# Turning the routed tiles by DMA transpose instead of on TensorE, with the last layer two tiles behind

## The diff under test

The gathered rows `xg`, their turned form `xgT`, the hidden rows `hr` and their turned form `hT` move to parts of `xT` that the shared network has finished with, each four deep. SyncE turns both by `dma_start_transpose`, the rows of tile n+2 ahead of the hidden rows of tile n; the transposes on TensorE and the copies on ScalarE are gone, and so are the clearing writes of GpSimd, with four gathers now issued at the start. The order on TensorE becomes h(n), y(n-2), with the last layer's results in four banks of PSUM. The weights of the last layer and the adds to the output follow one tile later than before.

```diff
-        xgT = [xc[:, 5*DM+i*512:5*DM+(i+1)*512].bitcast(BF16) for i in range(2)]
...
-        hT = [hb[:, i*DM:(i+1)*DM] for i in range(2)]
-        xg = [xc[:, 4*DM+i*512:4*DM+(i+1)*512].bitcast(BF16) for i in range(2)]
-        xg += [hb[:, (2+i)*DM:(3+i)*DM] for i in range(2)]
+        sel = [sb(f"sel{i}", [128, DM], BF16) for i in range(2)]
...
-        htb = rt[:].bitcast(BF16)
+        PYR = PY + [rt[:], ptb[:].bitcast(F32)]
...
+        xg = [xT_v[:, i, 0:DM] for i in range(4)]
+        xgT = [xT_v[:, i, DM:2*DM].rearrange("p (c t) -> p c t", c=KC) for i in range(4)]
+        hr = [xT_v[:, 4 + i, 0:DM] for i in range(4)]
+        hT = [xT_v[:, 4 + i, DM:2*DM].rearrange("p (c t) -> p c t", c=KC) for i in range(4)]
...
+                def turn_rows(n):
+                    i, k = n % 4, n // 4
+                    y.wait_ge(s_xg[i], 16 * (k + 1))
+                    if n >= 4:
+                        y.wait_ge(t_h3, U_R0 + 2 * (n - 3))
+                    y.dma_start_transpose(out=xgT[i], in_=xg[i]).then_inc(s_xgT[i], 16)
+
+                def turn_hidden(n):
+                    i = n % 4
+                    y.wait_ge(s_hb, U_R0 + 2 * (n + 1))
+                    if n >= 4:
+                        y.wait_ge(t_y, Y_R0 + 2 * (n - 3))
+                    y.dma_start_transpose(out=hT[i], in_=hr[i]).then_inc(s_hT[i], 16)
+
+                turn_rows(0)
+                turn_rows(1)
+                for n in range(NR):
+                    if n + 2 < NR:
+                        turn_rows(n + 2)
+                    turn_hidden(n)
...
                 def rows(n):
                     if n >= 4:
-                        g.wait_ge(t_xtr, n - 3)
+                        g.wait_ge(s_xgT[n % 4], 16 * (n // 4))
...
-                rows(0)
-                rows(1)
+                for n in range(4):
+                    rows(n)
...
-                    if n > 0 and nxt(n - 1) is not None:
-                        g.wait_ge(t_y, Y_R0 + 2 * n)
-                        weights(nxt(n - 1), 2)
+                    if n > 1 and nxt(n - 2) is not None:
+                        g.wait_ge(t_y, Y_R0 + 2 * (n - 1))
+                        weights(nxt(n - 2), 2)
...
-                    if n > 1:
-                        add_rows(n - 2)
+                    if n > 2:
+                        add_rows(n - 3)
...
-                row_transposes(0)
                 for n in range(NR):
                     routed_h(n)
-                    if n + 1 < NR:
-                        row_transposes(n + 1)
-                    if n > 0:
-                        routed_y(n - 1)
-                    hidden_transposes(n)
+                    if n >= 2:
+                        routed_y(n - 2)
+                routed_y(NR - 2)
                 routed_y(NR - 1)
...
                 for n in range(NR):
                     silu(U_R0 + 2 * n)
                     silu(U_R0 + 2 * n + 1)
-                    if n + 1 < NR:
-                        row_evict(n + 1)
-                    hidden_evict(n)
```

More of the change, by code:

```diff
@@ L168, in build_program @@
         h1s = [sb(f"h1s{i}", [128, SUB], F32) for i in range(2)]
-        hT = [hb[:, i*DM:(i+1)*DM] for i in range(2)]
-        xg = [xc[:, 4*DM+i*512:4*DM+(i+1)*512].bitcast(BF16) for i in range(2)]
-        xg += [hb[:, (2+i)*DM:(3+i)*DM] for i in range(2)]
+        sel = [sb(f"sel{i}", [128, DM], BF16) for i in range(2)]
         yo = xo
-        hr = [sb(f"hr{i}", [128, DM], BF16) for i in range(2)]
         PH0 = ps("PH0", [128, SUB], F32)
@@ L195, in build_program @@
         iota = cbf[:, 384:512]
-        selA = [hr[i][:].rearrange("p (m r) -> p m r", m=8) for i in range(2)]
+        selA = [sel[i][:].rearrange("p (m r) -> p m r", m=8) for i in range(2)]
         selB = [xT_v[:, g, 0:8*NV*NR].rearrange("p (m k j) -> p m k j", m=8, k=NV)
                 for g in range(8)]
+        xg = [xT_v[:, i, 0:DM] for i in range(4)]
+        xgT = [xT_v[:, i, DM:2*DM].rearrange("p (c t) -> p c t", c=KC) for i in range(4)]
+        hr = [xT_v[:, 4 + i, 0:DM] for i in range(4)]
+        hT = [xT_v[:, 4 + i, DM:2*DM].rearrange("p (c t) -> p c t", c=KC) for i in range(4)]
         lists = rt[:, 0:NV*NR].rearrange("p (k j) -> p k j", k=NV)
@@ L235, in build_program @@
         s_yst = sem("s_yst")
+        s_xgT = [sem(f"s_xgT{i}") for i in range(4)]
+        s_hT = [sem(f"s_hT{i}") for i in range(4)]
         s_xo = [sem(f"s_xo{i}") for i in range(4)]
@@ L249, in build_program @@
         s_aself, s_rstd = sem("s_aself"), sem("s_rstd")
-        s_hT, t_htr = sem("s_hT"), sem("t_htr")
-        s_sig, s_silu, s_xgt = sem("s_sig"), sem("s_silu"), sem("s_xgt")
+        s_sig, s_silu = sem("s_sig"), sem("s_silu")
         t_tr, t_q, t_gq, t_k, t_gk = (sem("t_tr"), sem("t_q"), sem("t_gq"), sem("t_k"),
@@ L255, in build_program @@
         t_wvr, t_r, t_g, t_pos = sem("t_wvr"), sem("t_r"), sem("t_g"), sem("t_pos")
-        t_h1, t_h3, t_y, t_xtr = sem("t_h1"), sem("t_h3"), sem("t_y"), sem("t_xtr")
-        g_xg = sem("g_xg")
+        t_h1, t_h3, t_y = sem("t_h1"), sem("t_h3"), sem("t_y")
         with nc.Block() as block:
@@ L418, in _ @@
                     g.wait_ge(s_ln2st[p], 16 * (NT // 2))
-                for p in range(2):
-                    g.memset(xg[p], 0.0).then_inc(g_xg, 1)
-                g.wait_ge(g_xg, 2)
                 g.wait_ge(s_ent, 1)
-                rows(0)
-                rows(1)
+                for n in range(4):
+                    rows(n)
                 g.wait_ge(t_h1, U_R0)
@@ L430, in _ @@
                 weights(NRB, 2)
[L431 to L435, removed]
                 def nxt(n):
@@ L448, in _ @@
                         weights(nxt(n), 1)
-                    if n > 0 and nxt(n - 1) is not None:
-                        g.wait_ge(t_y, Y_R0 + 2 * n)
-                        weights(nxt(n - 1), 2)
-                    if n == 1:
+                    if n > 1 and nxt(n - 2) is not None:
+                        g.wait_ge(t_y, Y_R0 + 2 * (n - 1))
+                        weights(nxt(n - 2), 2)
+                    if n == 2:
                         for tt in range(4):
                             g.wait_ge(s_xost[tt], 16 * NSUB)
-                    if n > 1:
-                        add_rows(n - 2)
-                add_rows(NR - 2)
-                add_rows(NR - 1)
+                    if n > 2:
+                        add_rows(n - 3)
+                for n in range(NR - 3, NR):
+                    add_rows(n)
                 g.wait_ge(s_yst, 16 * NR)
@@ L647, in _ @@
                             list_sums(SUM_Y[n, k])
-                def row_transposes(n):
-                    t.wait_ge(s_xg[n % 4], 16 * (n // 4 + 1))
-                    if n > 0:
[L652 to L656, removed]
                 def routed_h(n):
                     a, u0, k = stream(ORD[n]), U_R0 + 2 * n, step_in_stream(ORD[n])
-                    xgT_v = xgT[n % 2].rearrange("p (c t) -> p c t", c=KC)
-                    t.wait_ge(s_xgt, n + 1)
+                    t.wait_ge(s_xgT[n % 4], 16 * (n // 4 + 1))
                     for m, banks, done, inc in ((0, H1, s_silu, t_h1), (1, H3, s_hb, t_h3)):
@@ L666, in routed_h @@
                             for c in range(KC):
-                                ins = t.matmul(banks[half], xgT_v[:, c, :],
+                                ins = t.matmul(banks[half], xgT[n % 4][:, c, :],
                                                wv[3 * a + m][:, c, half*512:(half+1)*512],
@@ L670, in routed_h @@
                             ins.then_inc(inc, 1)
[L672 to L681, removed]
                 def routed_y(n):
                     a, k = stream(ORD[n]), step_in_stream(ORD[n])
-                    yu = Y_R0 + 2 * n
-                    hT_v = hT[n % 2].rearrange("p (c t) -> p c t", c=KC)
                     t.wait_ge(s_we[a][2], 16 * (k + 1))
-                    t.wait_ge(s_hT, n + 1)
+                    t.wait_ge(s_hT[n % 4], 16 * (n // 4 + 1))
                     for h in range(2):
-                        t.wait_ge(s_yev, yu + h - 1)
+                        yu = Y_R0 + 2 * n + h
+                        if n == 1:
+                            t.wait_ge(s_ent, 1)
+                        else:
+                            t.wait_ge(s_yev, yu - 1 if n == 0 else yu - 3)
                         for j in range(KC):
-                            ins = t.matmul(PY[h], hT_v[:, j, :],
+                            ins = t.matmul(PYR[yu % 4], hT[n % 4][:, j, :],
                                            wv[3 * a + 2][:, j, h*512:(h+1)*512],
@@ L1084, in _, with weigh @@
                             route_first()
-                v.wait_ge(s_ent, 1)
[L1086 to L1105, removed]
+                def weigh(n):
+                    w = entw[:, ORD[n]:ORD[n]+1]
+                    for h in range(2):
+                        yu = Y_R0 + 2 * n + h
+                        v.wait_ge(t_y, yu + 1)
+                        if h == 0 and n >= 4:
```

(16 more changed lines are left out.)

## What the kernel has to compute

```python
x = x + attention(layernorm(x))
xt = layernorm(x)
w, idx = top_k(sigmoid(xt @ gate_w.T + gate_b), 2);  w = w / (sum(w) + 1e-8)
for e in range(6):                       # only the rows routed to e have a weight
    h = silu(xt @ ew1[e].T) * (xt @ ew3[e].T)
    y = y + ge[:, e:e+1] * (h @ ew2[e].T)
z = silu(xt @ fc1.T) * (xt @ fc2.T) @ fc3.T
x = x + y + z
```

## Baseline

| what | value |
|---|---|
| median of 3 runs | 1663.28 us (1662.21 to 1663.35) |
| the profiled execution: its time, its span | 1661.34 us, 1659.4 us (slowest core) |
| spans of the 8 cores | 1632.0 to 1659.4 us |
| busy: TensorE (PE), VectorE (DVE), ScalarE (ACT), GpSimd (POOL) | 94%, 43%, 30%, 25% |
| chain that ended last | PE 75%, DMA 10%, DVE 8%, issue 5% |
| DMA queue q0 (software): packets, MB, share of 16 engines | 72352, 146.94, 50.5% |
| DMA queue q1 (hardware): packets, MB, share of 16 engines | 24624, 88.50, 16.8% |
| last-layer matmuls of the routed stage (L692) | 1104, 250.5 us |
| first-layer matmuls of the routed stage (L667) | 824 + 824 recorded, 194.6 + 194.7 us |

### Its profile

The page is one execution under the profiler, slowest core; times in us unless marked ns, Lnnn a source line. Parts: engine busy times, 40 slices in busy tenths (PEclk is TensorE's granted clock), DMA queues, the critical chain, the costliest instruction groups (busy, mean ns, idle before and its releaser), DMA issues.

```text
span 1659.4 us, 25384 instructions; the slowest of 8 cores (1632.0 to 1659.4 us)
## 1 busy us (share of the span) xinstructions
PE 1562.9 (94%) x8771; PEld 754.2 (45%) x8771; DVE 716.8 (43%) x1291; ACT 503.7 (30%) x679; POOL 418.8 (25%) x382
## 2 busy tenths in 40 slices
PE   4999999869998999989989999999999998999995
PEld 2444444334443444434434444444444544444442
DVE  4998777344554545457622222222222222222221
ACT  4887333032222222211112322322222222222221
POOL 1000000000000000001034545544455444544541
PEclk9999999999999999999999999999999999999998
DMA  9999999797698887999373334385343387444454
GB/s 200 223 208 154 166 110 110 112 278 172 201 193 256 197 209 213 162 164 259 133 235 62 61 76 77 47 229 186 74 78 64 65 214 213 63 72 77 62 120 121
DMA packets 101707, 245.45 MB, mean 148 GB/s; under 512 B 35022, under 2 KB 35406, under 8 KB 98896
## 3 DMA queue, kind: packets, MB, share of 16 engines
q0 software_dynamic: 72352, 146.94, 50.5%
q1 hardware_dynamic: 24624, 88.50, 16.8%
q10 hardware_dynamic: 4608, 8.39, 1.4%
HBM read 612.03 MB, written 115.87 MB: 439 GB/s over the span
## 4 chain that ended last, share of the span: by engine, by line
PE 75%; DMA 10%; DVE 8%; issue 5%; ACT 1%; POOL 0%; DVEq 0%; ACTq 0%; SPq 0%; POOLq 0%
PE PY L692 13%; PE PH L667 13%; PE PC L667 13%; PE PA L477 7%; PE PY L598 5%; PE PC L477 5%; PE PH L579 5%; PE PH L588 4%; DMA x_cache<-xc 2%; DVE wbuf L771 2%; PE PA L547 2%; PE ptb L654 2%; PE rt L679 2%; DMA xc<-we_cache,widx 1%; DMA w<-we_cache,widx 1%
## 5 line engine op out<-in xcount | busy, mean ns | idle before, releaser
L384 POOL DMA_INDIRECT w<-we_cache,widx x172 | 173.3, 1007 | 343.0 <-PE PY L692 167.8
L692 PE MATMUL PY<-w,hb 128*128 128x512 bf16 x1104 | 250.5, 380 | 2.4 <-ACT hb L1237 1.4
L477 PE MATMUL PA<-w,xT 128*128 128x512 bf16 x1024 | 234.8, 383 | 3.6 <-DVE w L783 3.6
L667 PE MATMUL PH<-w,xc 128*128 128x512 bf16 x824 | 194.6, 379 | 3.1 <-ACT xc L1228 1.5
L1036 DVE TENSOR_TENSOR hr<-h1s,PH 128x512 bf16<-128x512 f32 x69 | 47.4, 688 | 347.3 <-PE PH L667 342.4
L667 PE MATMUL PC<-w,xc 128*128 128x512 bf16 x824 | 194.7, 379 | 0.0
L1103 DVE TENSOR_SCALAR xo<-PY,entw 128x512 f32<-128x512 f32 x138 | 103.5, 751 | 181.1 <-PE PY L692 168.8
L692 PEld LDWEIGHTS PY<-w,hb 128*128 128x128 bf16 x1104 | 105.4, 98 | 117.6 <-issue 4.0
L477 PEld LDWEIGHTS PA<-w,xT 128*128 128x128 bf16 x1024 | 98.2, 98 | 120.2 <-issue 9.2
L1228 ACT ACTIVATE xc<-ptb 128x1024 bf16<-128x1024 bf16 x69 | 70.7, 1024 | 254.7 <-PE ptb L654 249.3
L1237 ACT ACTIVATE hb<-rt 128x1024 bf16<-128x1024 bf16 x69 | 70.7, 1024 | 202.1 <-PE rt L679 202.1
(11 more groups left out here) (146 smaller groups left out, 1640.4 us busy)
## 6 DMA issues: line engine op xcount, KB each, us to landing
xc<-x SPq DMA_DIRECT2D x64, 512.0 KB, 8.9
x_cache<-xc SPq DMA_DIRECT2D x32, 512.0 KB, 10.2
xo<-x_cache SPq DMA_DIRECT2D x32, 512.0 KB, 7.5
out<-xo SPq DMA_DIRECT2D x32, 512.0 KB, 5.4
we_cache<-ew1t POOLq DMA_DIRECT2D x6, 2048.0 KB, 39.1
we_cache<-ew3t POOLq DMA_DIRECT2D x6, 2048.0 KB, 41.8
we_cache<-ew2t POOLq DMA_DIRECT2D x6, 2048.0 KB, 45.9
ln_cache<-xc ACTq DMA_DIRECT2D x32, 256.0 KB, 8.5
```

Source lines behind the costliest of these rows:

```text
L384: g.indirect_dma_start(out=wb[3 * a + m][:, :], out_offset=None, in_=we_hbm[m][:, :], in_offset=IOA(ap=widx[:, j:j+1], axis=0), bounds_che ...
L477: ins = t.matmul(dst[:, h*512:(h+1)*512], xT_v[:, c, i*128:(i+1)*128], wv[w][:, c, h*512:(h+1)*512], start=(c == 0), stop=(c == KC - 1))
L667: ins = t.matmul(banks[half], xgT_v[:, c, :], wv[3 * a + m][:, c, half*512:(half+1)*512], start=(c == 0), stop=(c == KC - 1))
L692: ins = t.matmul(PY[h], hT_v[:, j, :], wv[3 * a + 2][:, j, h*512:(h+1)*512], start=(j == 0), stop=(j == KC - 1))
```

## Timing with the edit

New time over old: 0.9946, so faster.

The changed kernel takes 1654.43 us (median of 13 runs) against 1663.35 us for the kernel before in the same series; the ratio is 0.9946 with a 95% interval of 0.9921 to 0.9972. The profiled execution took 1648.02 us, its slowest core 1646.4 us.

What follows compares the result with a forecast made beforehand. The prediction took TensorE to bound the routed stage. From 1663 us it took off 62 us of transposes and added 5 us, giving 1606 us, range 1596 to 1790 us.

Steps and rivals of the forecast that it cites:

- its sign: Whole kernel: the change makes it faster, chance 0.62, against same 0.05 and slower 0.33.
- The bound and the saving: Routed stage: TensorE is the bound; removing its transposes saves 69 x 0.90 = 62 us, all on the path.
- Latency is therefore hidden; only throughput can hurt: Turns in the routed stage: four-deep buffers give a hidden turn some 20 us before it is needed, a row turn more.
- two small terms: Stage edges: first routed matmul slips 2 to 4 us behind the last output store; contention at weight changes may cost 3 us.
- The strongest way to the other side: SyncE turns: 256-byte pieces at 139 ns, 17.8 us per tile, time near 2114 us; slower had chance 0.33.
- The forecast's own price: DMA turns: one takes 0.83 us of all engines, at the hardware queue's rate of about 317 GB/s.
- the wait for gathered rows would go: Start of the routed stage: the 4.19 us wait goes, as four gathers are issued ahead of the weights.
- The 5 us that the sum adds for the edges: Edges of the routed stage: said to nearly cancel, entered as +5 in 1663 - 62 + 5.

## Review

### Why the prediction was right in its sign and wrong in its size

**The bound and the saving were right.** The forecast took TensorE as the bound and the transposes as 62 us on the path. The tile's period fell from 11.26 to 10.36 us. With all weight loads of the routed stage left out of both kernels, except those of the first tile, the stage took 722.9 us with the change and 780.9 without it (median of the 8 cores), 58.0 us less.

**The failed step is "Latency is therefore hidden; only throughput can hurt", with its two small terms**: 2 to 4 us for the later first matmul, where the first turn stands behind the last output store, and 3 us for contention at weight changes. On the median core they measured about 22 and 24 us. The forecast held a slack of about 20 us or more against an assumed landing time of a few us, and did not ask how long a turn takes beside megabytes of weight loads. That is the main cause of the measured outcome: a turn consists of 1024 packets of 256 bytes, and while weights load, its queue passes only about one packet for each 16 KB packet of the loads (149 and 154 in 7 us), where turns alone passed 2141 in 2 us. So a turn issued into a burst of loads lands only about when the burst is through.

At the start there is no slack at all: the first routed matmul needs the first turn, while three loads of 2 MB pass at about 330 GB/s. The forecast was right that output stores stand ahead of that turn; their 4 KB packets, too, went one for one with the load packets (254 and 251 in 14 us), so that the turn's own pieces began some 15 us after its issue. With the first turn cut into eight pieces and each landing marked, the first 32 KB landed 22.35 us after issue, and the other seven within 2.3 us of it. The stores are not needed for the delay: at the first of the two later places, where none is on the queue, the chain of waits shows the slack used up by a gather of 8.40 us and a turn of 31.39 us, and at the other by an add to the output of 14.63 us, a gather of 8.05 us and a turn of 25.70 us, one after the other.

**The balance of the stage**, median of the cores, from the two traces:

| term | us |
|---|---|
| transposes off TensorE, 69 x 0.90 | -62 |
| first matmul: 23.2 us of wait in place of 1.5 | +22 |
| later waits for turned rows, 47.3 - 23.2 | +24 |
| waits for weights 7.5 in place of 2.7, for gathered rows 0 in place of 2.8 | +2 |
| half clock after three stalls, about 2.35 us each (5.81 - 3.46 at the first) | +7 |
| sum | -7 |
| measured, 787.3 to 779.2 | -8 |

On six of the 8 cores most of the waits for weights is one wait of 6.4 to 7.8 us near the end, for weights of the last layer. The change loads these one tile later than before; that this is the reason was not tested.

That loads cause the waits for turns was shown twice. Without the loads, these waits are 5.8 us in place of 47.3. With the second stream's first loads held back until the first three turns had landed, the first wait was 5.5 us in place of 23.2, the waits for weights grew by 6.8 us, and the stage was 10 us shorter; the whole time, 1652.96 us against 1667.82 for the kernel before, does not resolve that gain from the plain change's.

**The strongest way to the other side did not come about, though half of it was true.** It said that turns would run as 256-byte pieces at 139 ns each, 8.9 us a turn. The pieces are that small, but a packet costs 28 ns of an engine, 1.8 us a turn, so throughput was not the limit: without weight loads TensorE does not wait for a turn after the first tile. The price was taken from a queue whose packets average 1.9 KB (78.46 MB in 41604) and include the accumulating stores. The forecast's own price, 0.83 us a turn from the hardware queue's rate, was less than half of that, which cost nothing without the loads.

**The forecast that the wait for gathered rows would go was right**: 4.19 us on the slowest core, now none. The 5 us that the sum adds for the edges does not follow from its terms, 2 to 4 and 3 less 4.19, which make about 2; that is small beside what was missed. The range, 1596 to 1790 us, held the time, but by luck: it was wide because of the slow pieces, which did not come. A change of under 2%, the outcome measured, had been given a chance of 0.05; 1606 us was far too low.

### What to carry to other kernels

When small transfers replace work of an engine, price each by when it is issued, not by its bytes alone. Count the packets of the transfer, and of what stands ahead of it on its queue, against the packets of the loads beside it: if one passes for each load packet, a transfer of many pieces lands about when the burst ends (here 6 MB of loads at 330 GB/s, about 20 us). So look first at where bursts start with no slack, at the head of a stage above all, and issue what is needed first ahead of them. A saving on the busiest engine is worth its full sum only if the new wait's worst landing time, not its usual one, fits the slack.

### What the runs showed of the hardware beyond this

- A queue's record of a DMA transpose is the time of handing it on: 1.2 to 1.7 us for the first six of eight 128x128 pieces, the first of which landed 22.35 us after its issue, and about 1.25 us for 128x1024 elements in the undisturbed stage; up to 24 us for others issued beside weight loads. The landing shows in the record of an engine that waits for it.
- TensorE's granted clock sank to 0.50 (1.2 GHz) in the stalls and was still there as work began again: the first eight matmuls took 3.57 us in place of 1.89.
- The turns' packets, about 33.8 MB in 39.3% of 680 us on 16 engines without weight loads, come to 127 GB/s of their own busy time, where other traffic ran beside them; in 2 us with turns alone they moved 266 GB/s. The Trainium skill, page "Advanced Engine Details and Errata", section "X-Bar Transpose (TRN2)", expects 350 to 400 GB/s for such transposes; no run shows that rate.
- Weight loads cost the kernel before more on its slowest core than on the others: 798.1 us of stage with them and 780.9 without, where the median core lost 6.4 us.
